# Picking experts with VectorE's eight-largest instructions, and an attention loop written out

## The edit

Ranks by pairwise comparison give way to VectorE's instruction for the eight largest of a row (with eight experts: the logits sorted) and the one for their positions; the first two positions, compared with the experts' numbers, give the picks, and their sum the members. Sorted logits are kept in place of logits and ranks, and the experts' weights are worked out from them. The row maxima are transposed as they are, in float32, and ScalarE's copy out of PSUM scales and negates them. The hardware loop of all engines in the first stage is written out for all batches (`run_all` in place of `run_steps`).

```diff
@@ attention, ScalarE @@
                 def neg_maxT_copy(b):
                     act.wait_ge(neg_maxT_ready, b.idx + 1)
-                    copy(neg_maxT[:, b.slot], f16_proj[0:H, 0:T]).then_inc(neg_maxT_copied, 1)
+                    a.activation(neg_maxT[:, b.slot], ps_proj[0:H, 0:T], ACT.Copy,
+                                 scale=-1.0 / MSCALE).then_inc(neg_maxT_copied, 1)
...
                 def logits_copy(b):
                     act.wait_ge(logits_ready, b.idx + 1)
-                    wait(act, ranked, RANKING * b.idx)
+                    wait(act, ranked, RANKING * b.idx - 2)
                     src = ps_out[:, 0:RB * E].rearrange("p (r e) -> p r e", r=RB)
                     copy(score[:, :, :], src).then_inc(logits_copied, 1)
-                    copy(logits[:, bass.ds(b.idx * RB, RB), :], src).then_inc(logits_copied, 1)
@@ attention, VectorE @@
-                def neg_max_of(b):
-                    dve.wait_ge(max_done, b.idx * UNITS + UNITS)
-                    wait(dve, neg_maxT_ready, b.idx)
-                    v.tensor_scalar(neg_max[:, :, :].rearrange("p r h -> p (r h)"),
-                                    row_max[:, :, :].rearrange("p r h -> p (r h)"), -1.0 / MSCALE, None,
-                                    ALU.mult).then_inc(neg_max_made, 1)
...
-                def compare(b):
-                    dve.wait_ge(logits_copied, 2 * b.idx + 1)
-                    wait(dve, ranked, RANKING * b.idx)
-                    f, e = (score[:, :, :].unsqueeze(a).broadcast_to([P, RB, E, E]) for a in (2, 3))
-                    v.tensor_tensor(above[:, :, :, :], f, e, ALU.is_gt).then_inc(ranked, 1)
-                    v.tensor_tensor(no_less[:, :, :, :], f, e, ALU.is_ge).then_inc(ranked, 1)
-
-                def break_ties(b):
+                def top_logits(b):
+                    dve.wait_ge(logits_copied, b.idx + 1)
+                    for r in range(RB):
+                        v.max(sorted_logits[:, bass.ds(b.idx * RB + r, 1), :].rearrange("p a e -> p (a e)"),
+                              score[:, r]).then_inc(ranked, 1)
+
+                def top_experts(b):
                     wait(dve, ranked, RANKING * b.idx + 2)
-                    v.tensor_tensor(no_less[:, :, :, :], no_less[:, :, :, :],
-                                    earlier[:, :, :].unsqueeze(1).broadcast_to([P, RB, E, E]), ALU.mult).then_inc(ranked, 1)
-
-                def rank_above(b):
-                    wait(dve, ranked, RANKING * b.idx + 3)
-                    v.tensor_tensor(above[:, :, :, :], above[:, :, :, :], no_less[:, :, :, :], ALU.max).then_inc(ranked, 1)
-
-                def rank_of(b):
+                    for r in range(RB):
+                        v.max_index(order[:, r], sorted_logits[:, bass.ds(b.idx * RB + r, 1), :].rearrange("p a e -> p (a e)"),
+                                    score[:, r]).then_inc(ranked, 1)
+
+                def picks(b):
+
                     wait(dve, ranked, RANKING * b.idx + 4)
-                    v.tensor_reduce(rank[:, :, :], above[:, :, :, :], AX.X, ALU.add).then_inc(ranked, 1)
-
-                def picks(b):
-
+                    wait(dve, placed, PLACING * b.idx)
+                    v.tensor_tensor(pick[:, :, :, :], number[:, :].unsqueeze(1).unsqueeze(1).broadcast_to([P, 2, RB, E]),
+                                    order[:, :, 0:2].rearrange("p r k -> p k r").unsqueeze(3).broadcast_to([P, 2, RB, E]),
+                                    ALU.is_equal).then_inc(ranked, 1)
+
+                def members(b):
                     wait(dve, ranked, RANKING * b.idx + 5)
                     wait(dve, counted, b.idx)
-                    wait(dve, placed, PLACING * b.idx)
-                    v.tensor_scalar(member[:, :, :], rank[:, :, :], 1.5, None, ALU.is_lt).then_inc(ranked, 1)
-                    for k in range(2):
-                        v.tensor_scalar(pick[:, k], rank[:, :, :], float(k), None, ALU.is_equal).then_inc(ranked, 1)
-                    v.tensor_copy(ranks[:, bass.ds(b.idx * RB, RB), :], rank[:, :, :]).then_inc(ranked, 1)
+                    v.tensor_tensor(member[:, :, :], pick[:, 0], pick[:, 1], ALU.add).then_inc(ranked, 1)
...
-                        if s == 8 and (b := at(-2)):
-                            compare(b)
+                        if s == 9 and (b := at(-2)):
+                            top_logits(b)
                         if s == 10 and (b := at(-2)):
-                            break_ties(b)
-                        if s == 11 and (b := at(-2)):
-                            rank_above(b)
+                            top_experts(b)
                         if s == 1 and (b := at(-3)):
-                            rank_of(b)
+                            picks(b)
                         if s == 3 and (b := at(-3)):
-                            picks(b)
+                            members(b)
...
-                        if s == 11 and (b := at(1)):
-                            neg_max_of(b)
                 dve.wait_ge(tables_in, 16)
-                run_steps(dve, NB, step, period=2 * RING)
+                run_all(NB, step, -4, 4, RING)
@@ attention, TensorE @@
                 def neg_maxT_of(b, more):
-                    pe.wait_ge(neg_max_made, b.idx + 1)
+                    pe.wait_ge(max_done, b.idx * UNITS + UNITS)
...
                     for r in range(RB):
-                        ins = t.transpose(f16_proj[0:H, r * P:(r + 1) * P], neg_max[:, r], ident16[:, :])
+                        ins = t.transpose(ps_proj[0:H, r * P:(r + 1) * P], row_max[:, r], ident[:, :])
                     ins.then_inc(neg_maxT_ready, 1)
...
-                run_steps(pe, NB, step, period=2 * RING)
+                run_all(NB, step, -4, 4, RING)
```

More of the change, by code:

```diff
@@ L31 @@
 NWEIGHTS = 14
-NCONSTS = 22
+NCONSTS = 21
 E = 8
@@ L39 @@
 ROWLEN = C + 4
-RANKING = 9
+RANKING = 6
 PLACING = 5
@@ L110, in run_all, with attention @@
         step(lambda d: Batch(t + d, (t + d) // ring, (t + d) % ring, (t + d) % 2) if 0 <= t + d < nb else None)
-def attention(nc, logits, ranks, next_row, x1_all, x, weights, tables, xs_dram, scratch):
+def attention(nc, sorted_logits, next_row, x1_all, x, weights, tables, xs_dram, scratch):
     NB = x.shape[0]
@@ L162, in attention @@
         ones = sb("ones", [P, P], F16)
-        earlier = sb("earlier", [P, E, E], F32)
+        number = sb("number", [P, E], F32)
         ids = sb("ids", [P, 2, RB * NB], I32)
@@ L186, in attention @@
         row_max = sb("row_max", [P, RB, H], F32)
-        neg_max = sb("neg_max", [P, RB, H], F16)
         neg_maxT = sb("neg_maxT", [H, RING, T], F16)
@@ L201, in attention @@
         score = sb("score", [P, RB, E], F32)
-        above = sb("above", [P, RB, E, E], F32)
-        no_less = sb("no_less", [P, RB, E, E], F32)
-        rank = sb("rank", [P, RB, E], F32)
+        order = sb("order", [P, RB, E], mybir.dt.uint32)
         pick = sb("pick", [P, 2, RB, E], F32)
@@ L249, in attention @@
         max_done = sem("max_done")
-        neg_max_made = sem("neg_max_made")
         neg_maxT_ready = sem("neg_maxT_ready")
@@ L344, in step @@
                         sp.dma_start(x1_all[:, bass.ds(b.idx * RB, RB)], x1[:, b.slot, 0, :, 0:C]).then_inc(x1_kept[b.slot], 16)
-                run_steps(sp, NB, step, period=2 * RING)
+                run_all(NB, step, -4, 4, RING)
                 for s in range(RING):
@@ L366, in _ @@
                 made(g.memset(ones[:, :], 1.0))
-                made(g.memset(earlier[:, :, :], 1.0))
+                made(g.iota(number[:, :], pattern=[[1, E]], base=0, channel_multiplier=0,
+                            allow_small_or_imprecise_dtypes=True))
                 made(g.memset(x1[:, :, :, :, C:ROWLEN].rearrange("p s k r a -> p (s k r) a"), 0.0))
@@ L382, in _ @@
                                      pattern=[[1, P]], channel_multiplier=-1))
-                made(g.affine_select(out=earlier[:, :, :], in_=earlier[:, :, :], compare_op=ALU.is_gt, fill=0.0, base=0,
-                                     pattern=[[1, E], [-1, E]], channel_multiplier=0))
                 made(g.memset(v_aug[:, :, :, :, DC:DC + 1].rearrange("p s r h a -> p (s r h) a"), 1.0))
@@ L475, in step @@
                         rope_sum_of(b, 3)
-                run_steps(pool, NB, step, period=2 * RING)
+                run_all(NB, step, -4, 4, RING)
                 for s in range(RING):
@@ L608, in _ @@
                 act.wait_ge(consts_made, NCONSTS)
-                run_steps(act, NB, step, period=2 * RING)
+                run_all(NB, step, -4, 4, RING)
             @block.vector
@@ L670, in max_of @@
                     if u == 0:
-                        wait(dve, neg_max_made, b.idx)
+                        wait(dve, neg_maxT_ready, b.idx)
                     if r < 2:
@@ L999, in pv @@
                     else:
-                        wait(pe, logits_copied, 2 * b.idx)
+                        wait(pe, logits_copied, b.idx)
```

(29 more changed lines are left out.)

## What the kernel has to compute

```python
# attention, 16 heads, head size 8 + 32
kv_c = rms_norm(x @ W_kv) * g_kv;  q_c = x @ W_q
q = concat([q_c @ W_qdec, rope(q_c @ W_qrope)]);  k = concat([kv_c @ W_kdec, rope(x @ W_krope)])
scores = where(causal, q @ k.T * scale, -inf)
x = layernorm(x + softmax(scores) @ v @ W_o)
# experts
probs = softmax(x @ gate_w.T)                 # 8 experts
top_w, top_i = top_k(probs, 2)
top_w = top_w / (top_w.sum() + 1e-9)
h = gelu(x @ w1 + b1);  out_all = h @ w2 + b2
out = (out_all[top_i] * top_w).sum()
x = layernorm(x + out)
```

## Baseline

| | before |
|---|---|
| median of 3 | 1147.0 us (1146.9 to 1149.13) |
| the profiled execution | 1149.09 us, span 1147.1 us |
| busy over the span | PE 82%, DVE 68%, ACT 60%, POOL 66% |
| from 750 us on | PE 273.48, DVE 113.40, ACT 248.99, POOL 254.91 us busy of 397 |
| 480 to 490 us | PE 9.59 us busy (112 matmuls), DVE 9.46, PE clock 1.00 |
| 490 to 500 us | PE 6.21 us busy (46 matmuls), DVE 5.56, PE clock 0.72 |
| 110 to 120 us | PE 9.53 us busy (111 matmuls), DVE 9.70, PE clock 1.00 |

### Profiler output for the unedited kernel

How to read it: one execution, slowest core, us unless ns; L and a number is a source line. 1 busy time by engine, 2 the same in 40 slices (tenths; PEclk the granted TensorE clock), 3 DMA queues, 4 the chain that set the end, 5 groups by cost and what they waited for, 6 DMA issues and landing times. The chain is left out here.

```text
span 1147.1 us, 31807 instructions
## 1 busy us (share of the span) xinstructions
PE 943.4 (82%) x10021; PEld 781.9 (68%) x10144; DVE 777.9 (68%) x1946; ACT 689.5 (60%) x1683; POOL 756.1 (66%) x839
## 2 busy tenths in 40 slices
PE   3579999999998999989999999893189999999400
PEld 2457777777776777767777777662079999999400
DVE  5587999999997999979999999753431111111285
ACT  1355666666665566646666666561277777777376
POOL 5765566776675767756677677335247877778575
PEclk9799999999998999989999999996599999999755
DMA  1554654564464545634455456411763232321465
GB/s 54 125 106 98 126 116 94 134 133 107 110 136 97 126 94 128 136 96 109 110 135 127 97 125 131 103 35 43 173 165 85 84 83 79 86 79 59 116 185 167
DMA packets 141333, 126.08 MB, mean 110 GB/s; under 512 B 13312, under 2 KB 109840, under 8 KB 141168
## 3 DMA queue, kind: packets, MB, share of 16 engines
q1 hardware_dynamic: 130064, 102.84, 39.0%
q0 software_dynamic: 8640, 17.97, 5.2%
q10 hardware_dynamic: 2464, 3.18, 1.1%
HBM read 32.23 MB, written 24.31 MB: 49 GB/s over the span
## 5 line engine op out<-in xcount | busy, mean ns | idle before, releaser
L542 ACT ACTIVATE p<-ps_exp 128x512 f32<-128x512 f32 x384 | 230.7, 603 | 203.4 <-PE ps_exp L984 130.3
L674 DVE TENSOR_REDUCE row_max<-ps_max 128x2 f32<-128x512 f32 x256 | 174.8, 683 | 41.8 <-PE ps_max L961 38.5
L398 POOL TENSOR_TENSOR rope_sum<-rope_cos,rope_sin 128x512 f32<-128x512 f32 x128 | 164.3, 1283 | 10.4 <-DVE rope_sin L718 10.4
L1289 POOL DMA_INDIRECT y_dram<-ys,xs x142 | 138.7, 977 | 47.7 <-issue 42.6
L1450 DVE TENSOR_TENSOR ys<-ps_y,b_sb 128x256 f32<-128x256 f32 x71 | 30.1, 425 | 196.9 <-PE ps_y L1523 195.8
L446 POOL DMA_INDIRECT xs_dram<-x,row_no x128 | 129.2, 1009 | 32.6 <-issue 30.5
L1523 PE MATMUL ps_y<-w_sb,hid 128*128 x1136 | 139.1, 276 | 4.4 <-DMA w_sb<-w 3.9
L1523 PEld LDWEIGHTS ps_y<-w_sb,hid 128*128 128x128 f32 x1136 | 132.8, 192 | 5.7 <-issue 5.0
L412 POOL TENSOR_TENSOR parts<-rope_sum,parts 128x512 f16<-128x512 f32 x64 | 74.5, 1164 | 71.3 <-ACT parts L485 71.3
L1344 ACT ACTIVATE hid<-ps_h,b_sb 128x256 f32<-128x256 f32 x284 | 111.5, 475 | 13.3 <-PE ps_h L1512 13.2
L959 PE MATMUL ps_max<-k_stack,q_stack 120*128 120x256 f16 x512 | 100.0, 277 | 16.0 <-issue 7.3
(11 more groups left out here) (192 smaller groups left out, 2394.7 us busy)
## 6 DMA issues: line engine op xcount, KB each, us to landing
k_stack<-parts SPq DMA_DIRECT2D x96, 256.0 KB
q_stack<-parts SPq DMA_DIRECT2D x96, 256.0 KB
xs<-xs_dram SPq DMA_DIRECT2D x71, 132.0 KB, 2.3
y<-y_dram SPq DMA_DIRECT2D x32, 256.0 KB, 3.4
k_stack<-parts SPq DMA_DIRECT2D x96, 64.0 KB
q_stack<-parts SPq DMA_DIRECT2D x96, 64.0 KB
x_in<-x SPq DMA_DIRECT2D x32, 128.0 KB, 6.0
x_res<-x SPq DMA_DIRECT2D x32, 128.0 KB, 6.1
```

The lines of the kernel that those rows point to most:

```text
L398: g.tensor_tensor(rope_sum[:, s], rope_cos[:, s], rope_sin[:, s], ALU.add).then_inc(sum_done, 1)
L542: a.activation(dst, ps_exp[:, u % 2], ACT.Exp, scale=SCALE).then_inc(exp_done, 1)
L674: v.tensor_reduce(row_max[:, 1, h:h + 2], ps_max[:, u % 2].rearrange("p (h t) -> p h t", h=2), AX.X, ALU.max).then_inc(max_done, 1)
L1289: g.indirect_dma_start(out=y_dram, out_offset=bass.IndirectOffsetOnAxis(ap=xs[:, b.slot, r, C:C + 1].bitcast(I32), axis=0), in_=ys[:, b.sl ...
```

## Timing with the edit

Slower: a run takes 0.81% more time than it did.

| | before | after |
|---|---|---|
| median | 1147.53 us (1146.9 to 1149.13) | 1156.82 us (1155.69 to 1158.9) |
| ratio to before | | 1.0081, 95% interval 1.0063 to 1.0099 |
| span of the profiled execution | 1147.1 us | 1155.0 us |
| VectorE busy | 777.9 us | 693.2 us |
| from one batch to the next | 22.38 us, 28.94 and 28.80 at the loop's returns | 23.0 us throughout |

The change makes the kernel 0.8% slower, though VectorE is busy for 85 us less. The last line of the table is from the timeline: ScalarE copies the transposed maxima out of PSUM once a batch, so the starts of that copy mark the batches. From the first to the last of the 32 copies there pass 690.3 us before and 699.9 us after, 9.6 us more. Behind the last copy the spans hold 386.9 and 386.7 us: what follows takes as long as before.

The account below looks back on a forecast made before the run. The prediction took VectorE and TensorE, limiting each other, to bound the attention stage. From 1147 us it took 22 us for cheaper batches and 12 us for the loop's returns, giving 1113 us, range 1096 to 1132.

Parts of the forecast that it names:

- Both engines limit each other, twelve banks a batch: Attention stage: VectorE 94.08% and TensorE 94.79% busy, coupled by two PSUM banks of scores passed twelve times a 22.3 us batch.
- About 5 us of small VectorE instructions go, 1.8 us come: 3.2 us a batch: Attention stage: removed small VectorE instructions save some 5 us, new ones cost 1.8; VectorE falls to 18 of 22.3 us.
- the three dear instructions: Removed small VectorE instructions of 1.148, 1.055 and 1.066 us, said to end only with a GpSimd addition running beside them.
- 0.8 us of it comes through a batch, 22 us in all: Attention stage: TensorE, idle 1.2 us a batch, does not shrink; about 0.8 of 3.2 us gained over some 28 batches.
- Two returns of the loop, 12 us: Loop returns near 350 and 490 us lose about 6 us at the stretch there; writing the loop out saves 12 us.
- The sum: Whole kernel: 1147 - 22 - 12 = 1113 us, with the experts' stage unchanged.
- The way it saw to be slower: Six new routing instructions each wait 1.1 us for GpSimd, 6.6 us a batch against 5 removed: about 1180 us; slower 0.05.

## Afterwards

### Why the prediction of a gain was wrong

**The main cause.** The change takes out VectorE's negation of the row maxima, and with it the copy that freed their tile. The first maximum of each batch now waits 2.4 us until TensorE has transposed the maxima of the batch before, and TensorE then waits 1.1 us for VectorE. A batch takes 23.0 us, where with a second buffer of maxima and nothing else altered it takes 21.59 us and the kernel 1117.1 us (0.9741 of before) in place of 1156.82 (1.0081). In the kernel before, this part of the change alone costs 27 us (1173.01 against 1145.73). Added to the routing and the written-out loop, it costs 39 us: with the negation put back the ratio to before is 0.9743, and 1.0081 / 0.9743 = 1.035.

**Both engines limit each other, twelve banks a batch: right, and used wrongly.** The prediction named this coupling. What follows from it is that a new wait of the one can hold up the other. For the negation it counted only the 1.148 us that VectorE is freed of, and put the wait that comes in its place at nothing; of the waits by semaphore that the change moves it looked at none. The step is one line, which the diff as printed above leaves out:

```diff
                     if u == 0:
-                        wait(dve, neg_max_made, b.idx)
+                        wait(dve, neg_maxT_ready, b.idx)
```

It stands ahead of a batch's first maximum. The first is an event of VectorE's own order, already past; the second is one of TensorE's, which lies behind a rotary product and two banks of scores of the next step. This is the step that failed: VectorE waits 2.4 us a batch there, and the batch grows by 1.4 us.

**About 5 us of small VectorE instructions go, 1.8 us come: 3.2 us a batch.** Nearly right. Beside the three dear instructions seven small ones go and not six, 1.84 us together, so 5.1 us go in all. Two of the eight-largest at 155 ns, two position searches at 159 and two loads for them at 76, the picks at 181 and the members at 1226 make 2 x 0.155 + 2 x (0.159 + 0.076) + 0.181 + 1.226 = 2.2 us, 0.4 more than forecast. That makes 2.9 us less by the rows. VectorE's busy time over four whole batches fell from 84.37 us (243.4 to 332.92 us) to 73.50 (248 to 340 us), by 2.7 us a batch where 3.2 were forecast.

**0.8 us of it comes through a batch, 22 us in all.** It did not come in the changed kernel. Once the new wait is away it is nearly right: with two buffers of maxima batches go from 22.38 to 21.59 us, TensorE from 94.79 to 98.62% busy, and the kernel gains 19 us over the old one with its loop written out (1135.91 to 1117.1). With the wait batches take 23.0 us, or 23.2 with the old routing: while the wait stands, the cheaper routing is worth only 0.2 us a batch, probably because VectorE then stands idle anyway.

**Two returns of the loop, 12 us.** Right. A return costs 28.94 + 21.68 - 2 x 22.38 = 5.9 us (the first has a batch of 28.94 us and then one of 21.68), and writing the loop out alone saved 9.8 us (1145.73 to 1135.91; ratio 0.9889 to 0.9937, so 7 to 13 us). Fetching the longer code cost the other batches nothing, 22.38 us before and after.

**The sum.** From the first to the last of the 32 copies of the maxima there pass 690.3 us before, 678.2 us with the loop written out alone (12.1 less) and 699.9 us after the whole change (21.7 more, 0.7 us for each of the 31 steps): 9.6 us more in all; the medians differ by 9.3. The prediction of 1113 us fits the kernel without the new wait: with the negation put back the changed kernel takes 1116.89 us, with two buffers of maxima 1117.1.

**The way it saw to be slower** was GpSimd holding up all six new routing instructions for 1.1 us each. Only the last of them, the members' addition, is held up (1226 ns); the other kinds take 76 to 181 ns. The slower result came by another way.

### What to carry to other kernels

When a small instruction is taken out because another engine can do its work for nothing, ask which tile it read and who may overwrite that tile now: an instruction that scales is also a copy, and ends a buffer's life early. In the diff, look for each wait whose semaphore passes from the engine's own to another's, and place the event in the other engine's order; if it lies behind work of the next step, give the tile a second buffer. In the profile the sign here was that two coupled engines both became less busy while the span grew.

### What the runs showed of the hardware

**Who starts first pays nothing.** The same negation of 128x32 values took 1.24 us when it started 0.11 us behind GpSimd's float32 addition, ending 0.04 us after it, and 0.18 us when it started 0.04 us ahead; GpSimd's addition took 1.31 and 1.27 us, so it lost nothing that these rows show when it was the second. Over all 32 batches the negation's median is 1240 ns in the kernel before and 181 ns in the changed kernel with the negation put back. The members' addition after the change shows the first case again (start, duration):

```profile
414.82 1.29 POOL L393 TENSOR_TENSOR rope_sum<-rope_cos,rope_sin 128x512 f32<-128x512 f32 x1
...
414.86 1.28 DVE L765 TENSOR_TENSOR member<-pick 128x16 f16<-128x16 f32 x1
```

The Trainium skill, SBUF — State Buffer, section "Who interferes with whom", says that a VectorE instruction in a two-port mode contends with GpSimd, that whichever issues first gets the shared ports for its whole instruction, and that a VectorE instruction with two inputs in SBUF contends with a GpSimd instruction that reads SBUF. The negation has one input, and its 1.24 and 0.18 us agree with the first rule if it runs in such a mode, which no trace shows; the members' addition has two, and its 1.28 us agree with the last. So a duration read from such a row is the neighbour's, and says little of what the instruction will cost in another place.

**A return of the loop costs two things.** In the kernel before, TensorE's sequence at the first return is this (start, duration, engine and line):

```profile
351.49 0.43 PE L860 MATMUL ps_proj<-w_qkv,xT 128*128 128x96 f16 x6
355.44 0.61 PE L959 MATMUL ps_max<-k_stack,q_stack 120*128 120x256 f16 x2 [3.52 <-issue]
...
357.76 2.77 PE L860 MATMUL ps_rope<-xT,w_rope 128*128 128x256 f16 x12
```

TensorE starts nothing for 3.52 us, and behind that the 12 matmuls of a rotary product take 2.77 us where they take 1.47 to 1.48 us otherwise: at a granted clock of 0.72 over these 10 us, part of them ran at the lower level of 1.2 GHz after TensorE had stood still for those 3.52 us. The Trainium skill, Runtime: NRT & Kernel Launch, section "Instruction fetch mechanics", says that a taken branch out of the window of pages already fetched stalls the engine until its target is there; the gap here is gone in the kernel that is written out and otherwise unchanged. That the 3.52 us were spent on such a fetch, and not on something else that a return of the loop brings, no run here shows.
